# Transposes of quantised rows by DMA, quantising on ScalarE, and the plus one of q and k in other instructions

**Trace summary.** One profiled execution on the slowest core, in us unless ns is written; L12 is line 12 of the kernel. 1 busy time (PEld: TensorE's weight loads), 2 busy tenths in 40 slices (PEclk: granted clock), 3 DMA queues, 4 the chain that ended last, 5 costly groups with the idle time before them and its releaser, 6 DMA issues. The chain is left out here.

```text
span 329.6 us, 5060 instructions
## 1 busy us (share of the span) xinstructions
PE 299.3 (91%) x1696; PEld 215.6 (65%) x1696; DVE 271.4 (82%) x391; ACT 216.4 (66%) x357; POOL 247.4 (75%) x216
## 2 busy tenths in 40 slices
PE   4999889999998989999998999999999988789764
PEld 3867666675686658755885578666877676457342
DVE  2487977886989887978999789998999899876852
ACT  1534565677778966578868776797758574754732
POOL 1029758645896896987977987859795899995893
PEclk9999999999999999999999999999999999999969
DMA  8951200200000000030120000200000000001012
GB/s 250 337 150 38 65 2 0 65 0 2 1 0 2 16 1 18 16 98 1 34 80 1 18 16 22 76 1 16 18 33 0 18 0 32 18 1 66 17 38 75
DMA packets 16137, 13.49 MB, mean 41 GB/s; under 512 B 3760, under 2 KB 15856, under 8 KB 16112
## 3 DMA queue, kind: packets, MB, share of 16 engines
q1 hardware_dynamic: 15504, 12.59, 12.1%
q10 hardware_dynamic: 608, 0.59, 0.5%
HBM read 8.98 MB, written 4.19 MB: 40 GB/s over the span
## 5 line engine op out<-in xcount | busy, mean ns | idle before, releaser
L1320 POOL TENSOR_TENSOR shared<-shared 128x704 f32<-128x704 f32 x32 | 56.9, 1786 | 6.3 <-ACT shared L1018 6.3
L1780 DVE TENSOR_TENSOR shared<-sw_b,ps_gu 128x1408 f32<-128x1408 f32 x30 | 48.4, 1615 | 7.2 <-PE ps_gu L340 7.0
L340 PE MATMUL ps_front<-xT_hi,Wc_hi 128*128 128x512 f32 x96 | 44.6, 464 | 0.9 <-DVE kphi L1698 0.9
L340 PE MATMUL ps_gu<-W1T,shared 128*128 128x512 bf16 x180 | 40.7, 362 | 2.0 <-DVE shared L1780 1.2
L340 PE MATMUL ps_front<-xT_lo,Wc_hi 128*128 128x512 f32 x96 | 37.9, 395 | 0.0
L340 PE MATMUL ps_front<-xT_hi,Wc_lo 128*128 128x512 f32 x96 | 37.8, 394 | 0.0
L1311 POOL TENSOR_TENSOR attn<-rcp,num 128x512 f32<-128x512 f32 x16 | 22.4, 1402 | 19.8 <-DVE rcp L1731 19.8
L1304 POOL TENSOR_TENSOR num<-qphi,kvsum 128x512 f32<-128x512 f32 x16 | 25.0, 1559 | 14.7 <-DVE kvsum L1720 14.7
L1018 ACT ACTIVATE shared<-shared,ymax 128x704 f32<-128x704 f32 x32 | 28.0, 880 | 10.8 <-DVE shared L1780 10.4
L1031 ACT ACTIVATE shared<-ps_hT,unbias 128x768 bf16<-128x768 f16 x32 | 28.5, 890 | 7.4 <-PE ps_hT L637 7.3
L1339 POOL TENSOR_TENSOR shared<-shared 128x256 f32<-128x256 f32 x32 | 26.6, 831 | 7.5 <-DVE shared L1807 7.4
(11 more groups left out here) (197 smaller groups left out, 796.0 us busy)
## 6 DMA issues: line engine op xcount, KB each, us to landing
out_dram<-shared SPq DMA_DIRECT2D x32, 128.0 KB, 1.7
x_in<-in_x_dram SPq DMA_DIRECT2D x7, 512.0 KB, 3.9
shared<-in_L_ffn_w_gate_up_dram SPq DMA_DIRECT2D x1, 1408.0 KB, 9.7
shared<-in_L_attn_W_qkv_dram SPq DMA_DIRECT2D x3, 256.0 KB, 5.1
shared<-in_L_ffn_w_down_dram SPq DMA_DIRECT2D x1, 704.0 KB, 11.0
x_in<-in_x_dram ACTq DMA_DIRECT2D x1, 512.0 KB, 5.0
shared<-in_L_cond_Wt_dram SPq DMA_DIRECT2D x1, 256.0 KB, 3.6
shared<-in_L_cond_W_base_dram SPq DMA_DIRECT2D x1, 256.0 KB, 5.4
```

Source lines behind the costliest of these rows:

```text
L340: return nc.tensor.matmul(o, lhsT, rhs, start=start, stop=stop)
L1320: nc.gpsimd.tensor_tensor(gu[:, j, F:F2], gu[:, j, F:F2], gu[:, j, 0:F], ALU.mult).then_inc(s_hid, 1)
L1780: V.tensor_tensor(gu[:, j, :], sw_b[:], gu_bank(m, j)[:, 0:F2], ALU.mult).then_inc(s_gu, 1)
```

**Timings so far.**

| what | before |
|---|---|
| median of 3 runs | 334.35 us |
| profiled execution, its time | 332.44 us |
| its span | 329.6 us |
| TensorE matmul (PE) busy | 299.3 us, 91% |
| VectorE (DVE) busy | 271.4 us, 82% |
| GpSimd (POOL) busy | 247.4 us, 75% |
| ScalarE (ACT) busy | 216.4 us, 66% |
| mean granted clock of TensorE | 0.99 |
| store of an output tile, issue to landing | 1.7 us |

**Reference program.**

```python
# attention on the conditioned x; phi(x) = elu(x) + 1
qkv = cond(x) @ W_qkv.T                  # cond: x @ W_base.T + low-rank term of the sequence's expert
q, k, v = phi(q), phi(k), v
kv_cumsum = cumsum(k * v); k_cumsum = cumsum(k)         # along the sequence
out = q * kv_cumsum / (q * k_cumsum + 1e-9)
x = x + out @ W_out.T * HD ** (-0.5)

# feed-forward on rows quantised to whole numbers -127..127
def quant_dequant(v): scale = max(|v|) / 127; return clip(round(v / scale), -127, 127) * scale
y = cond2(x)                                     # 256 wide
gate, up = split(quant_dequant(y) @ quant_dequant(w_gate_up).T)   # 704 each
h = silu(gate) * up
x = x + quant_dequant(h) @ quant_dequant(w_down).T
```

**Patch.**

- The quantised y rows are turned from the biased fp32 form into bf16 whole numbers by VectorE (`y_whole`, per two row tiles), and a DMA on SyncE's queue transposes each row tile (128x256) into place. The job `yqT_job` on TensorE and the copy `yqT_copy` on VectorE are gone.
- For the hidden rows of the first six chunks (24 of 32 row tiles), ScalarE makes bf16 whole numbers (`hid_whole`) and a DMA transposes the 128x768 tile. The last two chunks keep the transposes on TensorE and the copy on ScalarE.
- The quantising of the hidden rows (128x704, 32 times) moves from GpSimd to ScalarE.
- q's plus one on GpSimd becomes a multiply by 1 and an add.
- k's elu on VectorE becomes one instruction in place of two; its plus one becomes an instruction on ScalarE.
- The job lists of all engines are put in another order, and SyncE has one unrolled list with loads, transposes and stores.

```diff
-TAIL = ["out0", "out1", "xa", "y01", "y23", "yqT", "x1k01", "x1k23"]
+TAIL = ["out0", "out1", "xa", "y01", "y23", "x1k01", "x1k23"]
...
+        PE_ROWS = (NCH - 2) * TT
+        def by_dma(i):
+            return i < PE_ROWS
...
# SyncE
+            def y_transpose(m, b, t):
+                sp.wait_ge(s_yw, 2 * m + t // 2 + 1)
+                wait(sp, gu_ps, TT * (m - 2) + t + 1)
+                sp.dma_start_transpose(yqT[b][:, :, t * P:(t + 1) * P], yw[:, t, :]).then_inc(yT_in[t], 16)
+            def hid_transpose(m, j):
+                i = m * TT + j
+                sp.wait_ge(s_hw, i + 1)
+                wait(sp, dn_ps, i - 1)
+                sp.dma_start_transpose(hqT[j % 2][:], hw[j % 2][:]).then_inc(hT_in[j % 2], 16)
...
# TensorE
-            def yqT_job(n, b):
-                tail_begin(n, "yqT")
-                bank = tail_bank(n, "yqT")
-                pe.wait_ge(s_yq, 4 * n + 4)
-                o = bank.bitcast(F16)
-                for k in range(KD):
-                    for t in range(TT):
-                        last = nc.tensor.transpose(o[:, k * CH + t * P:k * CH + (t + 1) * P],
-                                                   yq[:, t, k * P:(k + 1) * P].bitcast(F16)[:, 0::2], ident16[:])
-                last.then_inc(tail_ps, 1)
             def gate_up(m, b, j):
+                pe.wait_ge(yT_in[j], 16 * (m + 1))
                 if j == 0:
-                    pe.wait_ge(s_yqT, m + 1)
...
             def down(m, j):
-                pe.wait_ge(s_hqT, i + 1)
+                if by_dma(i):
+                    pe.wait_ge(hT_in[j % 2], 16 * (i // 2 + 1))
+                else:
+                    pe.wait_ge(s_hqT, i - PE_ROWS + 1)
...
# ScalarE
+            def phi_k(n, k):
+                act.wait_ge(s_kelu, 2 * n + k + 1)
+                nc.scalar.activation(kphi[:, k, :], kphi[:, k, :], ACT.Identity, bias=one[:]).then_inc(s_kphi, 1)
...
+            def hid_quantise(m, j):
+                act.wait_ge(s_hquant, 2 * m + j // 2 + 1)
...
+                quantise(hq[j % 2][:, 0:F], gu[:, j, F:F2], hquant[:, j:j + 1]).then_inc(s_hq, 1)
+            def hid_whole(m, j):
+                i = m * TT + j
+                act.wait_ge(s_hq, i + 1)
+                wait(act, hT_in[j % 2], 16 * (i // 2))
+                nc.scalar.activation(hw[j % 2][:, 0:F], hq[j % 2][:, 0:F], ACT.Identity,
+                                     bias=unmagic[:]).then_inc(s_hw, 1)
...
# GpSimd
-                nc.gpsimd.tensor_scalar(qphi[:, k, :], qphi[:, k, :], 1.0, None, ALU.add).then_inc(s_qphi, 1)
+                nc.gpsimd.tensor_scalar(qphi[:, k, :], qphi[:, k, :], 1.0, 1.0, ALU.mult, ALU.add).then_inc(s_qphi, 1)
...
-            def hid_quantise(m, j):
-                pool.wait_ge(s_hquant, 2 * m + j // 2 + 1)
-                wait(pool, hT_ps, m * TT + j - 1)
-                nc.gpsimd.tensor_scalar(hq[j % 2][:, 0:F], gu[:, j, F:F2], hquant[:, j:j + 1], MAGIC, ALU.mult,
-                                        ALU.add).then_inc(s_hq, 1)
...
# VectorE
-            def elu_k(n, k):
+            def elu_k(n, b, k):
                 o = kphi[:, k, :]
                 dve.wait_ge(s_exp, 4 * n + 2 * k + 1)
-                V.tensor_scalar(o, o, 1.0, 1.0, ALU.subtract, ALU.add).then_inc(s_elu, 1)
-            def phi_k(n, b, k):
-                o = kphi[:, k, :]
-                dve.wait_ge(s_elu, 2 * n + k + 1)
-                V.scalar_tensor_tensor(o, head_bank(b, f"k{k}")[:], 1.0, o, ALU.add, ALU.max).then_inc(s_kphi, 1)
+                V.scalar_tensor_tensor(o, o, 1.0, head_bank(b, f"k{k}")[:], ALU.subtract, ALU.max).then_inc(s_kelu, 1)
...
-            def yqT_copy(n, b):
-                dve.wait_ge(tail_ps, tail_done(n, "yqT"))
-                wait(dve, gu_ps, TT * (n - 1))
-                V.tensor_scalar(yqT[b][:].rearrange("p k c -> p (k c)"), tail_bank(n, "yqT").bitcast(F16),
-                                HALF_BIAS, None, ALU.subtract).then_inc(s_yqT, 1)
+            def y_whole(n, g):
+                dve.wait_ge(s_yq, 4 * n + 2 * g + 2)
+                for t in (2 * g, 2 * g + 1):
+                    wait(dve, yT_in[t], 16 * n)
+                V.tensor_scalar(yw[:, 2 * g:2 * g + 2, :], yq[:, 2 * g:2 * g + 2, :], MAGIC, None,
+                                ALU.subtract).then_inc(s_yw, 1)
```

More of the change, by code:

```diff
@@ L149, in adaln_attn_ffn_kernel @@
         eps = sb("eps", [P, 1])
+        unmagic = sb("unmagic", [P, 1])
+        one = sb("one", [P, 1])
         magic = sb("magic", [P, 1])
@@ L180, in adaln_attn_ffn_kernel @@
         ymax = pair("ymax", [P, TT])
+        yw = sb("yw", [P, TT, D], BF16)
+        hw = [sb(f"hw{i}", [P, FP], BF16) for i in range(2)]
         yrecip = sb("yrecip", [P, TT])
@@ L227, in adaln_attn_ffn_kernel @@
         s_x1f, s_x1hi, s_zaf, s_split = sem("s_x1f"), sem("s_x1hi"), sem("s_zaf"), sem("s_split")
-        s_ystat, s_yq, s_yqT, s_x1k = sem("s_ystat"), sem("s_yq"), sem("s_yqT"), sem("s_x1k")
+        s_ystat, s_yq, s_yw, s_x1k = sem("s_ystat"), sem("s_yq"), sem("s_yw"), sem("s_x1k")
+        yT_in, hT_in = [sem(f"yT_in{t}") for t in range(TT)], [sem(f"hT_in{i}") for i in range(2)]
+        s_hw = sem("s_hw")
         gu_ps, hT_ps, dn_ps = sem("gu_ps"), sem("hT_ps"), sem("dn_ps")
@@ L324, in step @@
[L324 to L332, removed]
+                sp.dma_start(out_v[m * TT + j], fin[j][:]).then_inc(stored[j], 16)
+            def y_transpose(m, b, t):
+                sp.wait_ge(s_yw, 2 * m + t // 2 + 1)
+                wait(sp, gu_ps, TT * (m - 2) + t + 1)
+                sp.dma_start_transpose(yqT[b][:, :, t * P:(t + 1) * P], yw[:, t, :]).then_inc(yT_in[t], 16)
@@ new lines, in hid_transpose, with start_up @@
+            def hid_transpose(m, j):
[3 more added lines that the diff above has]
+                sp.dma_start_transpose(hqT[j % 2][:], hw[j % 2][:]).then_inc(hT_in[j % 2], 16)
+            def start_up():
+                load_x(1, 1)
+                load_x(3, 1)
+                load_x(2, 0)
+                y_transpose(0, 0, 0)
+                y_transpose(0, 0, 1)
+                y_transpose(0, 0, 2)
+                y_transpose(0, 0, 3)
+                y_transpose(1, 1, 0)
+                load_x(4, 0)
+                hid_transpose(0, 0)
+                y_transpose(1, 1, 1)
+                hid_transpose(0, 1)
+                y_transpose(1, 1, 2)
+                y_transpose(1, 1, 3)
+                hid_transpose(0, 3)
+                hid_transpose(0, 2)
+                y_transpose(2, 0, 0)
+                hid_transpose(1, 0)
+                store(0, 0)
+                store(0, 2)
+                y_transpose(2, 0, 1)
+                hid_transpose(1, 1)
+                y_transpose(2, 0, 2)
+                store(0, 1)
+                store(1, 0)
+                y_transpose(2, 0, 3)
+                hid_transpose(1, 2)
+                load_x(6, 0)
+                load_x(5, 1)
+                hid_transpose(1, 3)
+                store(0, 3)
+                y_transpose(3, 1, 0)
+                y_transpose(3, 1, 1)
+                hid_transpose(2, 0)
+                store(1, 2)
+                hid_transpose(2, 1)
+                y_transpose(3, 1, 3)
+                load_x(7, 1)
+                y_transpose(3, 1, 2)
+                store(1, 3)
+                store(2, 0)
+                store(1, 1)
+                hid_transpose(2, 2)
+                hid_transpose(2, 3)
+                y_transpose(4, 0, 0)
+                hid_transpose(3, 0)
+                y_transpose(4, 0, 1)
+                hid_transpose(3, 1)
+                y_transpose(4, 0, 3)
+                hid_transpose(3, 2)
+                store(2, 1)
+                y_transpose(4, 0, 2)
+                hid_transpose(3, 3)
+                y_transpose(5, 1, 1)
+                y_transpose(5, 1, 0)
+                store(2, 2)
+                store(2, 3)
+                hid_transpose(4, 0)
+                hid_transpose(4, 1)
+                y_transpose(5, 1, 2)
+                store(3, 0)
+                store(3, 3)
+                y_transpose(5, 1, 3)
+                store(3, 2)
+                hid_transpose(4, 2)
+                hid_transpose(4, 3)
+                store(3, 1)
+                y_transpose(6, 0, 0)
+                y_transpose(6, 0, 1)
+                store(4, 1)
+                hid_transpose(5, 0)
+                store(4, 3)
+                y_transpose(6, 0, 2)
+                store(4, 2)
+                hid_transpose(5, 1)
+                hid_transpose(5, 2)
+                y_transpose(6, 0, 3)
+                store(4, 0)
+                hid_transpose(5, 3)
+                store(5, 1)
+                y_transpose(7, 1, 0)
+                store(5, 0)
+                y_transpose(7, 1, 1)
+                y_transpose(7, 1, 2)
+                y_transpose(7, 1, 3)
+                store(5, 3)
+                store(6, 0)
+                store(5, 2)
+                store(6, 2)
+                store(6, 3)
```

(182 more changed lines are left out.)

699 lines of the change are left out of this document (315 added, 384 removed).

**Outcome.** Faster: a run takes 3.8% less time than it did.

The changed kernel takes 321.94 us (median of 4 runs, 319.47 to 322.7) against 334.48 us of the kernel before on the same chip (4 runs). The ratio is 0.9621, 95% interval 0.9558 to 0.9685: 12.5 us less. The profiled executions differ by 9.8 us of span, 329.6 to 319.8 us; that of the kernel before was one of its shorter ones (332.44 us), and the 9.8 us are what the traces can account for.

What follows compares the result with a forecast made beforehand. The prediction took TensorE to bound the steady part, with VectorE close behind. Some 12 us off for transposes, with about 3 us saved and 3 us lost at the end, took 334 us to 322 us, range 308 to 337.

Steps and rivals of the forecast that it cites:

- TensorE sets the pace: Steady part: TensorE bounds, busy 38.3 of 40 us, with VectorE at 36.3 and GpSimd at 33.6.
- two thirds of the 17.6 us of transposes: TensorE, steady part: 12.7 us of hidden and 4.9 us of y transposes go; some 12 us come off the span.
- VectorE limits nearly as much: Steady part: VectorE, busy 36.3 of 40 us, holds the saving to some 12 us; its job changes were unpriced.
- off the bounding engine: Steady part: GpSimd's lost quantising (30.8 us) and cheaper plus one, and ScalarE's added work, are not on the limiting engine.
- attention's waits: Steady part: the GpSimd and ScalarE changes shorten the waits of attention; no size given.
- 0.70 us was forecast: GpSimd, q's plus one: two-operation form takes about 0.70 us in place of 1.67, 15 us over 16.
- 38 forecast: ScalarE's added work: about 28 us of quantising and 10 us for k's plus one, staying under TensorE.
- the quantising, off GpSimd, saves 3 us: At the end, where GpSimd leads with 28.6 of 40 us, moving the quantising saves about 3 us.
- the DMA for y costs 3: At the end, y of the last chunk crosses a DMA, not a short TensorE job: about 3 us back.
- The way it could have gone wrong: Shared DMA queue outlasts a 37 us chunk; some six chunks 3 us longer, about 350 us; slower by over 1%: 0.18.

**Why the prediction was right, and what it left out.**

The forecast was 322 us (308 to 337), and the kernel took 321.94 us. The number was right, but the mechanism behind it was only half right.

**The main cause.** The 12.5 us need two things together: shorter jobs on TensorE, VectorE and GpSimd, and the rest of the change, that is the new job lists with the quantising on ScalarE and the transposes as DMA. With three engines' jobs shortened in the kernel before (most transposes left out, q's plus one as multiply and add, the first of k's two instructions left out) it took 332.7 us against 334.0 us. With three engines' jobs made long again in the kernel after (idle transposes on TensorE, q's plus one as a single add, k's elu in two steps) it took 340.3 us. With both it took 321.9 us. In the kernel after the three reliefs are worth 6.4 us (TensorE), 4.5 us (GpSimd) and 7.3 us (VectorE), each give or take about 3 us, measured by undoing each alone. That the new order is the part of the rest that matters is likely but not shown, as no kernel had the new order without the moved work.

**TensorE's transposes.** The forecast was that TensorE sets the pace and that two thirds of the 17.6 us of transposes, 12 us, come off the time. The size of the work was right: the transposes' busy time fell by 17.5 us, though TensorE's whole busy time by 13.8 us only. The step that failed is that the removal pays by itself. With 9.8 us of transposes taken from the kernel before and nothing else, 1.6 us came off, and with 192 idle ones put into the kernel after 6.4 us were lost. So the 12 us were not TensorE's alone, and that a sum built on them came within 0.1 us of the measured time is luck. A TensorE that is busy for 38 of 40 us looks like the only limit, but VectorE was busy for 36, and the lists wait for each other in a fixed order.

**VectorE.** The forecast said that VectorE limits nearly as much, and gave its lost and gained jobs no size. They counted as much as TensorE's: k's elu back in two steps cost 7.3 us. VectorE's busy time fell from 271.4 to 257.9 us. k's first instruction took 9.9 us away, y's conversion costs 2.5 us more than the copy did (5.5 to 8.0 us), and the rest was not forecast. Two scans and two arithmetic instructions got 6.0 us shorter together (of before, then of after):

```profile
L1708 DVE TENSOR_TENSOR_SCAN ksum<-keep,kphi 128x512 f32<-128x512 f32 x16 | 22.6, 1412 | 0.1
L1720 DVE TENSOR_TENSOR_SCAN kvsum<-keep,kv 128x512 f32<-128x512 f32 x16 | 21.8, 1359 | 0.1
L1726 DVE SCALAR_TENSOR_TENSOR lnd<-den,rcp 128x512 f32<-128x512 f32 x16 | 13.7, 853 | 0.3 <-ACT rcp L996 0.3
L1687 DVE TENSOR_TENSOR zs<-zf,zs 64x512 fp32r<-64x512 f32 x8 | 7.8, 974 | 1.2 <-ACT zs L898 1.0
```

```profile
L1816 DVE TENSOR_TENSOR_SCAN ksum<-keep,kphi 128x512 f32<-128x512 f32 x16 | 21.2, 1326 | 0.8 <-ACT kphi L1070 0.8
L1828 DVE TENSOR_TENSOR_SCAN kvsum<-keep,kv 128x512 f32<-128x512 f32 x16 | 20.4, 1274 | 0.1
L1834 DVE SCALAR_TENSOR_TENSOR lnd<-den,rcp 128x512 f32<-128x512 f32 x16 | 11.6, 741 | 0.0
L1801 DVE TENSOR_TENSOR zs<-zf,zs 64x512 fp32r<-64x512 f32 x8 | 6.7, 834 | 0.5
```

Less work on GpSimd does not explain this by its amount. The kernel before with q's plus one as multiply and add has GpSimd 14.7 us less busy, and there the four take 67.5 us in place of 65.9. What stands beside them in time may explain it, but no run shows that.

**GpSimd and ScalarE.** The forecast put their changes off the bounding engine and gave their effect on attention's waits no price. In the kernel after that is wrong: q's plus one back as a single add cost 4.5 us, with GpSimd only 66% busy. q's plus one fell from 1668 to 903 ns (0.70 us was forecast), and ScalarE rose by 40.3 us (38 forecast). Two terms that the forecast left out nearly cancel there: the hidden rows' conversion adds 20.6 us, and 24 of the 32 copies from PSUM, 21.3 us, are gone.

**The end.** The forecast was that the quantising, off GpSimd, saves 3 us and that the DMA for y costs 3. GpSimd was said to lead there with 28.6 of 40 us, but TensorE was busy for 28.5. The end, from the last chunk's output product on, went from 43.2 to 41.7 us. No run splits these 1.5 us, and the chain of waits at the end of the kernel before holds no quantising on GpSimd, so the saving of 3 us is not shown. The chain at the end of the kernel after does hold the DMA crossing of y twice, 2.3 us each time; its pieces around them, start and length in us:

```profile
278.91 0.89 ACT hw L1122
279.82 1.21 SPq L343
...
281.12 2.31 DMA shared<-yw
...
295.09 2.31 DMA shared<-yw
```

**The way it could have gone wrong.** The forecast feared that the transposes, loads and stores in one queue take longer than a chunk lasts (37 us was taken; a steady chunk lasts 35.3 us before and 33.2 after) and hold TensorE up, for about 350 us. It did not come about: the y transposes land after 2.3 us and the hidden ones after 2.8 us (medians), and TensorE's idle time before matmuls that wait for them is 3.1 and 5.4 us in total. But they are not free: on the chain of waits that ended last, the crossings of the hidden rows are 4% of the span and those of y 3%. And a crossing is longer where the queue is busy with other transposes, up to 6.0 us for a hidden tile. The chain of waits of the kernel after, in one steady chunk, start and length:

```profile
196.78 0.88 ACT hw L1122
...
197.68 1.21 SPq L343
...
198.98 1.20 SPq L337
...
200.27 4.37 DMA shared<-hw
...
204.68 0.83 PE ps_dn L451 x6
```

Two tiles are mixed in this chain. The conversion at 196.78 is that of the tile before, whose transpose and one of y keep the queue until 200.17 us. The tile that crosses here was converted from 198.65 us on, its transpose was issued at 200.27, and its down product starts at 204.68, 6.0 us after the conversion began. TensorE is idle for only 0.8 us before that product, because other jobs stand in between on its list. The Trainium skill's page "DMA: Bandwidth & Descriptors", section "Rules for kernel authors", advises to issue a DMA early and wait for its semaphore late, so that its fixed cost overlaps with compute. The trace agrees, with 8.5 us of matmul waiting over 56 transposes of 2.3 us and more.

**What stays open.** In no run was the old work complete in the new order: the quantising and the conversions stayed on ScalarE and the transposes in the DMA queue. The largest relief of GpSimd, the 30.8 us of quantising, was never put back alone, so its share of the 12.5 us is not known. The old order got it in one kernel only, with ScalarE's new jobs placed by hand, and that took 361 us, 26 us more than before. How much a better placing would give, and what single move in the lists matters most, was not tried.

**What to carry to other kernels.**

When several engines run fixed lists of jobs and wait for each other, busy shares don't tell what a shorter job is worth. Here TensorE, VectorE and GpSimd 6.8, 5.8 and 15.6 us less busy gave 1.3 us without a new order. Put such work back into the kernel whose order was fitted to the lighter jobs, and price it there. Fit the order again when jobs move, or a good change can look worthless or harmful: with the moved work in one placing in the old order the kernel here took 361 us in place of 335.

**What the runs showed of the hardware that was not expected.**

**Adding 1 on GpSimd by a single-operation tensor_scalar is slower than multiplying by 1 and adding 1 in one instruction.** On 128x512 fp32 the single add took 1484 ns at least, multiply and add 609 ns at least. It is not the order of the jobs: the single add put back into the kernel after took 1486 ns at least, and multiply and add in the kernel before 615 ns. Other operations were not tried. Minimum, median and maximum of both, before and after:

```profile
L1295 POOL TENSOR_SCALAR qphi<-qphi x16: 1484/1492/2398, 29.3 to 273.7; 128x512 f32<-128x512 f32 x16
```

```profile
L1439 POOL TENSOR_SCALAR qphi<-qphi x16: 609/618/1607, 32.3 to 265.6; 128x512 f32<-128x512 f32 x16
```

**The same GpSimd instruction takes 0.62 or 1.6 us by what VectorE does beside it.** In the timeline of the kernel after (start, length, engine), it is short beside VectorE's reduction of one operand and long beside a scan over two SBUF operands. Of its 16 executions the five that start while a scan runs took 1.46 to 1.61 us, and the other eleven, which meet no scan, 0.61 or 0.62 us:

```profile
182.98 1.61 DVE L1895 TENSOR_REDUCE hmax<-shared 128x2 f32<-128x1408 f32 x1
183.15 0.62 POOL L1439 TENSOR_SCALAR qphi<-qphi 128x512 f32<-128x512 f32 x1 [0.68 <-DVE qphi L1811]
```

```profile
199.38 1.22 DVE L1816 TENSOR_TENSOR_SCAN ksum<-keep,kphi 128x512 f32<-128x512 f32 x1
199.41 1.61 POOL L1439 TENSOR_SCALAR qphi<-qphi 128x512 f32<-128x512 f32 x1
```

The Trainium skill's "GPSIMD Engine Reference", section "1. Specifications", says that GpSimd's SBUF interfaces are shared with VectorE and contended by VectorE instructions with two SBUF inputs. The trace agrees, at 0.8 to 1.0 us more for this instruction. So what stands beside a job, which the order decides, also decides how long the job is.
